# Last stage of a graph-attention and feed-forward kernel: two additions and the bias moved to accumulating transfers

### What does this kernel compute?

```python
x = x + relu(gat(layernorm(x), edges) + gnn_bias)      # x is 3125 x 1024 f32, 50,000 edges, 4 heads of 256
h = layernorm(x)
xd, wd = mx_quantize(h), mx_quantize(ffn_weight)       # blocks of 32 along a row, FP6 e2m3 grid times the block's scale
x = x + xd @ wd.T + ffn_bias                           # weight 1024 x 1024
```

### What was edited?

Tiles 0, 1 and 2 keep the old way from `acc` to x1. From tile 3 on, ScalarE scales the own rows by `self_k`, which has no softmax sum in it, and GpSimd adds them to `acc` by an accumulating transfer. ScalarE multiplies by the ratio and applies Relu in one activation for each head. GpSimd adds x from HBM by a second accumulating transfer, and VectorE's moments wait for that. The bias is broadcast once into `bias_row`, and a third accumulating transfer for each tile puts it onto the output, ahead of the linear part. The two bias matmuls of each tile are gone. TensorE multiplies tile 0 before it transposes tile 1, and tile 1 before tile 2. Stores and loads follow the new signals, and the order of each engine's queue is another:

```diff
             def load_own(t):
 
                 if t >= 2:
+                    if t - 2 < EARLY:
+                        sp.wait_ge(x1_ready, t - 1)
+                    else:
+                        sp.wait_ge(own_added, 16 * (t - 2 - EARLY + 1))
+                sp.dma_start(own_row[t % 2][:, :], d_own[t * P:(t + 1) * P, :]).then_inc(own_in[t % 2], 16)
...
+            def add_own(t):
+                pool.wait_ge(own_scaled, t + 1)
+                if t > EARLY:
+                    pool.wait_ge(own_added, 16 * (t - EARLY))
+                nc.gpsimd.dma_start(acc[:, t, :], own_row[t % 2][:, :], accum_op=ALU.add).then_inc(own_added, 16)
+            def add_x(t):
+                pool.wait_ge(mixed, t - EARLY + 1)
+                if t > EARLY:
+                    pool.wait_ge(x_added, 16 * (t - EARLY))
+                for a, b in spans(t):
+                    nc.gpsimd.dma_start(acc[a:b, t, :], x[t * P + a:t * P + b, :], accum_op=ALU.add).then_inc(x_added, 16)
+            def add_bias(t):
+                pool.wait_ge(x1_out, 16 * (t + len(spans(t))))
+                if t >= 2:
+                    pool.wait_ge(stored[t % 2], rows(t - 2, 2))
+                for a, b in spans(t):
+                    nc.gpsimd.dma_start(out[t * P + a:t * P + b, :], bias_row[a:b, :], accum_op=ALU.add).then_inc(stored[t % 2], 16)
+            def add_linear(t):
+                pool.wait_ge(stored[t % 2], rows(t, 1))
                 pool.wait_ge(lin_ready, t + 1)
                 for a, b in spans(t):
                     nc.gpsimd.dma_start(out[t * P + a:t * P + b, :], lin[t % 2][a:b, :],
...
             unscale(0)
             rescale(0)
+            add_own(3)
             unscale(1)
-            for t in range(1, TILES):
+            add_own(4)
+            add_x(3)
+            rescale(1)
+            unscale(2)
+            add_x(4)
+            add_own(5)
+            pool.wait_ge(x_in, 16 * (EARLY + 1))
+            for t in range(2, TILES):
+                rescale(t)
                 if t + 1 < TILES:
                     unscale(t + 1)
-                rescale(t)
+                if t + 3 < TILES:
+                    add_x(t + 3)
+                if t + 4 < TILES:
+                    add_own(t + 4)
+                add_bias(t - 2)
                 if t >= 3:
-                    add(t - 3)
+                    add_linear(t - 3)
...
             def moments(t):
-                dve.wait_ge(x1_ready, t + 1)
+                if t < EARLY:
+                    dve.wait_ge(x1_ready, t + 1)
+                else:
+                    dve.wait_ge(x_added, after(t))
...
             moments(2)
+            low(0)
             root(2)
-            for t in range(1, TILES + 2):
-                if 0 <= t - 2 < TILES:
+            grid(1, None)
+            scales(2)
+            moments(3)
+            root(3)
+            scales(3)
+            low(1)
+            moments(4)
+            grid(2, 4)
+            for t in range(3, TILES + 2):
+                if t >= 4:
                     low(t - 2)
-                if t + 2 < TILES:
-                    scales_and_mix(t + 1, t + 2)
-                    x1(t + 2)
-                elif t + 1 < TILES:
+                if t + 1 < TILES:
                     scales(t + 1)
                 if t + 2 < TILES:
                     moments(t + 2)
...
+            def mix(t):
+
+                act.wait_ge(own_added, 16 * (t - EARLY + 1))
+                for h in range(HEADS):
+                    cols = slice(h * C, (h + 1) * C)
+                    last = nc.scalar.activation(acc[:, t, cols], acc[:, t, cols], ACT.Relu, scale=acc_w[:, t, h:h + 1])
+                last.then_inc(mixed, 1)
...
-            for t in range(2):
-                deviation(t)
-                norm(t)
+            deviation(0)
+            norm(0)
             scale_own(2)
-            for t in range(TILES):
-                if t >= 1:
+            deviation(1)
+            scale_own(3)
+            norm(1)
+            scale_own(4)
+            high(0)
+            deviation(2)
+            norm(2)
+            mix(3)
+            mix(4)
+            deviation(3)
+            norm(3)
+            high(1)
+            scale_own(5)
+            for t in range(2, TILES):
+                if t >= 3:
                     high(t - 1)
-                if t + 3 < TILES:
-                    scale_own(t + 3)
                 if t + 2 < TILES:
                     deviation(t + 2)
                     norm(t + 2)
-                if t >= 2:
-                    linear(t - 2)
+                if t + 3 < TILES:
+                    mix(t + 3)
+                if t + 4 < TILES:
+                    scale_own(t + 4)
+                linear(t - 2)
...
-                for half in range(2):
-                    cols = slice(half * 512, (half + 1) * 512)
-                    nc.tensor.matmul(mm_ps[j][:, cols], ones3[:, :], bias3[:, cols], start=True, stop=False)
...
-            turned(0)
-            for t in range(TILES):
+            for t in range(2):
+                turned(t)
+                products(t)
+            turned(2)
+            for t in range(2, TILES):
                 if t + 1 < TILES:
                     turned(t + 1)
                 products(t)
```

More of the change, by code:

```diff
@@ L1710, in finish @@
     ident, self_num, wdT, acc, zsum, tables = (g[k] for k in ("ident", "self_num", "wdT", "acc", "zsum", "tables"))
-    xp_inverse, wd_scale, wd_inverse = g["xp_inverse"], g["wd_scale"], g["wd_inverse"]
+    xp_scale, xp_inverse, wd_inverse = g["xp_scale"], g["xp_inverse"], g["wd_inverse"]
     LAST = TILES - 1
+    EARLY = 3
     XN = 3
@@ L1728, in finish @@
         lin = [sb(f"lin{j}", [P, D]) for j in range(2)]
-        bias3 = sb("bias3", [3, D], BF16)
-        ones3 = sb("ones3", [3, P], BF16)
+        bias_row = sb("bias_row", [P, D])
+        self_k = sb("self_k", [P, TILES, HEADS])
         stats = sb("fstats", [P, 2, 6])
@@ L1740, in finish @@
         mm_ps = [ps(f"fmm_ps{j}", [P, D]) for j in range(2)]
-        bias3_in = sem("bias3_in")
-        x_in = [sem(f"fx_in{j}") for j in range(2)]
+        x_in = sem("fx_in")
+        x_added = sem("x_added")
         own_in = [sem(f"own_in{j}") for j in range(2)]
+        own_added = sem("own_added")
+        mixed = sem("mixed")
         ratios_ready = sem("ratios_ready")
@@ L1760, in finish @@
         lin_ready = sem("lin_ready")
-        x1_out = [sem(f"x1_out{j}") for j in range(2)]
+        x1_out = sem("x1_out")
         stored = [sem(f"stored{j}") for j in range(2)]
@@ L1765, in finish, with after, rows @@
         spans = lambda t: ((0, P),) if t < LAST else ((0, LAST_EVEN), (LAST_EVEN, LAST_ROWS))
+        def after(t):
+            return 16 * (t - EARLY + len(spans(t)))
+        def rows(t, n):
+            return 32 * (t // 2) + 16 * n * len(spans(t))
         @block.sync
         def _(sp):
-            def load(t):
-                if t >= 2:
-                    sp.wait_ge(x1_ready, t - 1)
-                sp.dma_start(own_row[t % 2][:, :], d_own[t * P:(t + 1) * P, :]).then_inc(own_in[t % 2], 16)
-                for a, b in spans(t):
-                    sp.dma_start(xr[t % 2][a:b, :], x[t * P + a:t * P + b, :]).then_inc(x_in[t % 2], 16)
@@ L1777, in store @@
[L1777 to L1782, removed]
-            for t in range(2):
-                load(t)
-            sp.dma_start(bias3[:, :], g["d_bias"][1:2, :, :].rearrange("o a n -> (o a) n")).then_inc(bias3_in, 16)
-            load(2)
@@ L1788, in _, with load_own @@
[L1788 to L1793, removed]
+            def load_own(t):
+                if t >= 2:
[4 more added lines that the diff above has]
+                sp.dma_start(own_row[t % 2][:, :], d_own[t * P:(t + 1) * P, :]).then_inc(own_in[t % 2], 16)
@@ new lines, in load, with store @@
+            def load(t):
+                load_own(t)
+                sp.dma_start(xr[t % 2][:, :], x[t * P:(t + 1) * P, :]).then_inc(x_in, 16)
+            def store(t):
+                if t < EARLY:
+                    sp.wait_ge(x1_ready, t + 1)
+                else:
+                    sp.wait_ge(x_added, after(t))
+                if t >= 1:
+                    sp.wait_ge(x1_out, 16 * t)
+                for a, b in spans(t):
+                    sp.dma_start(out[t * P + a:t * P + b, :], acc[a:b, t, :]).then_inc(x1_out, 16)
@@ L1795, in _ @@
+            for t in range(EARLY):
+                load(t)
+            sp.dma_start(bias_row[:, :], g["ffn_bias"].unsqueeze(0).to_broadcast([P, D])).then_inc(x_in, 16)
+            for t in range(EARLY, EARLY + 2):
+                load_own(t)
+                store(t - EARLY)
+            for t in range(EARLY + 2, TILES):
+                load_own(t)
+                store(t - EARLY)
+            for t in range(TILES - EARLY, TILES):
+                store(t)
         @block.gpsimd
@@ L1807, in rescale @@
                                         op=ALU.mult).then_inc(xq_ready, 1)
-            def add(t):
```

(42 more changed lines are left out.)

### What does the profiler show before the change?

The page is one execution under the profiler, slowest core; times in us unless marked ns, Lnnn a source line. Parts: engine busy times, 40 slices in busy tenths (PEclk is TensorE's granted clock), DMA queues, the critical chain, the costliest instruction groups (busy, mean ns, idle before and its releaser), DMA issues. The chain is left out here.

```text
span 1553.5 us, 36733 instructions
## 1 busy us (share of the span) xinstructions
PE 1385.2 (89%) x10949; PEld 961.9 (62%) x10949; DVE 1254.1 (81%) x2681; ACT 855.4 (55%) x2181; POOL 697.1 (45%) x630
## 2 busy tenths in 40 slices
PE   7997878888999867899999999999997099999997
PEld 5785444554444356788888888888886044444443
DVE  7887888888984276787888888878886899999990
ACT  3665111111234377788888888888885334434421
POOL 1002600000136078776767677767763244444441
PEclk9898999999999989999999999999999589999999
DMA  6784753442345278999898989989997546676633
GB/s 219 255 281 152 250 173 142 141 141 90 122 169 185 101 248 276 313 317 328 321 349 317 333 321 336 324 320 333 329 334 252 169 136 168 177 183 178 156 72 47
DMA packets 111652, 351.84 MB, mean 226 GB/s; under 512 B 24594, under 2 KB 24866, under 8 KB 111324
## 3 DMA queue, kind: packets, MB, share of 16 engines
q0 software_dynamic: 69504, 223.72, 44.0%
q1 hardware_dynamic: 38716, 126.30, 23.7%
q10 hardware_dynamic: 3360, 0.91, 0.3%
HBM read 307.14 MB, written 68.88 MB: 242 GB/s over the span
## 5 line engine op out<-in xcount | busy, mean ns | idle before, releaser
L1684 PE MATMUL sum_ps<-xg,wgt 128*128 128x256 f16 x5280 | 600.6, 273 | 55.2 <-DMA xg<-d_xp,tables 26.5
L1656 ACT ACTIVATE wgt<-hot,tables 128x128 f16<-128x128 f16 x1760 | 544.0, 388 | 102.9 <-DVE hot L1595 66.6
L1684 PEld LDWEIGHTS sum_ps<-xg,wgt 128*128 128x128 f16 x5280 | 500.9, 98 | 118.3 <-ACT wgt L1656 41.0
L1571 POOL DMA_INDIRECT xg<-d_xp,tables x432 | 429.6, 994 | 181.6 <-issue 138.4
L1466 PE MATMUL xp_ps<-w,xh 128*128 128x512 f16 x1200 | 283.8, 387 | 15.3 <-DMA gbias<-d_bias 8.4
L1637 DVE TENSOR_TENSOR acc<-sum_ps,acc 128x1024 f32 x220 | 269.3, 1224 | 0.0
L2053 PE MATMUL fmm_ps<-wdT,tables 128*128 128x512 f16 x1200 | 265.9, 382 | 0.0
L2053 PEld LDWEIGHTS fmm_ps<-wdT,tables 128*128 128x128 f16 x1200 | 116.0, 98 | 148.6 <-issue 14.3
L1466 PEld LDWEIGHTS xp_ps<-w,xh 128*128 128x128 f16 x1200 | 113.7, 99 | 144.3 <-issue 22.1
L1396 ACT ACTIVATE xp<-xp_ps,half_scale 128x1024 f16<-128x1024 f32 x25 | 27.9, 1114 | 294.3 <-PE xp_ps L1480 294.3
L1603 DVE TENSOR_TENSOR wgt<-hot,tables 128x512 f16<-128x512 f16 x440 | 168.4, 426 | 0.1
(11 more groups left out here) (300 smaller groups left out, 1546.5 us busy)
## 6 DMA issues: line engine op xcount, KB each, us to landing
d_xnT<-xnT SPq DMA_DIRECT2D x25, 512.0 KB, 2.9
tables<-d_lo SPq DMA_DIRECT2D x40, 320.0 KB, 3.7
d_xp<-xp SPq DMA_DIRECT2D x25, 512.0 KB, 2.6
d_own<-xp_own SPq DMA_DIRECT2D x25, 512.0 KB, 4.0
own_row<-d_own SPq DMA_DIRECT2D x25, 512.0 KB, 4.1
wdT<-in_x_dram SPq DMA_DIRECT2D x24, 512.0 KB, 4.0
xnT<-d_xnT SPq DMA_DIRECT2D x24, 512.0 KB, 5.1
xr<-in_x_dram SPq DMA_DIRECT2D x24, 512.0 KB, 5.4
```

What stands on the lines that cost most here:

```text
L1571: nc.gpsimd.indirect_dma_start(out=xg[s][u][:, :, :].rearrange("p a n -> p (a n)"), out_offset=None, in_=d_xp, in_offset=bass.IndirectOffs ...
L1656: last = nc.scalar.activation(wgt[j % WB][u][:, h, :], hot[j % TURN][u][:, :], ACT.Copy, scale=col(numT[:, h, :], u, k))
L1684: last = nc.tensor.matmul(sum_ps[s][:, h * C:(h + 1) * C], w[u][:, a * HEADS + h, :], x[u][:, b, h * C:(h + 1) * C], start=(u == 0 and h % ...
```

### What were the times without the change?

| | before |
|---|---|
| median of 3 runs | 1553.07 us (1553.05 to 1555.73) |
| profiled execution, its own time | 1555.32 us |
| its span | 1553.5 us |
| mean granted TensorE clock | 0.964 |
| busy over the whole span: PE, DVE, ACT, POOL | 89%, 81%, 55%, 45% |
| 1300 to 1400 us (last stage): PE, DVE, ACT, POOL busy | 100.00, 97.29, 40.49, 43.85 us of 100 |
| 1300 to 1400 us: DMA share, moved | 0.69, 179 GB/s |
| first matmul of products, end of the last | 1246.4, about 1545.4 us |

### What was predicted before the run?

A loop through the transfer of x was to bound each last-stage tile at 17 us instead of 11.87: 103 us over twenty periods, start some 10 more, about 13 back, so 1553 + 100; predicted 1652 us, range 1600 to 1695.

### What happened to the run time?

Change in run time: +5.1%.

The kernel after takes 1633.4 us (median of 8 runs, 1631.38 to 1635.45) against 1553.72 us before (8 runs, 1552.15 to 1556.69). The ratio is 1.0509, with a 95% interval of 1.0496 to 1.0522: slower by 80 us. The prediction was 1652 us, range 1600 to 1695.

The account below looks back on a forecast made before the run.

Parts of the forecast that it names:

- That the moments would wait for a landing: Last stage: VectorE takes the moments of tile t+2 only after x is accumulated into it; landing put at 5.5 us.
- forecast ring: Last stage, grid to grid: rescale 1.91 us, unscale 2.73 us, moments and rounding, landing 5.5 us; some 16.6 us a tile.
- The other way that was weighed: Transfers into SBUF land within about 1 us and overlap; TensorE keeps 11.5 us, total 1543 us; faster given 4%.
- The 6.4 us of moments and rounding: VectorE in the last stage: two passes of 1.22 us, five of about 0.70 us, some 0.5 us of short ones.
- The periods were to add 103 us: Last stage: twenty periods of 17 us instead of 11.87 us add 103 us.
- That the transfers are a second floor, near the ring: Last stage: two plain and four accumulating transfers per tile take 3.1 + 13.0 = 16.1 us.
- That the load would delay the landing of x: Last stage: the landing, 5.5 us before, grows under the load of the added transfers; period taken as 17 us.
- The step to 17 us: Last stage: period taken as 17 us, above the 16.6 us loop and 16.1 us transfer floor, as the landing grows.
- The start: Start of the last stage: ScalarE scales loaded rows ahead of the first high halves, costing some 10 us.
- What was to be given back: End of the last stage: the last three tiles and the bias matmuls return about 13 us.

### Why was the prediction right?

**The main cause.** The kernel became slower because x now reaches a tile by a transfer that GpSimd issues behind the rescale of an earlier tile (its multiplication by the block scales) and the unscale of another (its division by them), while VectorE takes the tile's moments, which wait for that transfer, ahead of the rounding that the next rescale waits for. That is a ring, a loop of waits that closes on itself, of 15.4 us for each tile where TensorE needed 11.9. The trace after shows its parts: 3.73 us of rescale and unscale, 5.19 us from issue to moments, 6.45 us of moments and rounding. Twenty periods of 15.41 instead of 11.97 us are 69 of the 78 us between the two profiled spans. With GpSimd's unscale out of the ring the kernel took 1602.03 us, and 1594.47 us with the bias in matmuls as well. With the accumulations of x and of the own rows ahead of the rescale it took 1597.79 us, all transfers kept. The bias transfer alone, a fourth of the accumulating ones, taken out again changed nothing (1635.55 us).

**That the moments would wait for a landing: right in kind, a little large.** The forecast ring was 16.6 us and was rounded up to 17. The landing was put at 5.5 us, from the accumulating transfer of the kernel before; its median was 5.4 us, and in the turn from 1401.34 us on 5.19 us passed from issue to moments. The other way that was weighed, landings in SBUF within about 1 us and a faster kernel, is ruled out by this. The 6.4 us of moments and rounding came out at 6.45. The term that was mis-sized is the unscale: 2.73 us in the kernel before, 1.90 us after (1300 to 1500 us):

```profile
L1821 POOL TENSOR_TENSOR tables<-tables,finv 128x1024 f32<-128x1024 f32 x13 | 24.8, 1904 | 0.0
```

Before, VectorE's sum of Relu and x, which reads two tiles in SBUF, ran beside it (one from 1356.22 to 1357.38 us, the unscale from 1356.39). After, it is gone. The Trainium skill says, in SBUF — State Buffer, Who interferes with whom, that a VectorE instruction with two SBUF inputs contends with a GpSimd instruction that reads SBUF. By that rule the unscale should get shorter once that sum is gone, and these traces agree (2.73 to 1.90 us). The periods were to add 103 us and added 69, as 17 us was 1.6 us too long and the kernel before took 11.97 us and not 11.87. That is 34 us too many. The forecast of 1652 us lay only 19 us too high because the 13 us that it expected back at the end did not come: two errors against each other, which is luck.

**That the transfers are a second floor, near the ring: right in kind, too high.** Two plain and four accumulating transfers for a tile were put at 16.1 us. Where they did fill their engines (share 1.02, accumulations ahead of the rescale) the period was 14.06 us. An accumulating transfer cost 2.8 us after (72.2% of 15.4 us, over four) and not 3.26, a plain one 1.3 us (16.3%, over two) and not 1.55. So the ring, not the floor, set the pace. The floor showed only once the ring was opened: with the bias back in matmuls and the accumulations ahead of the rescale the kernel took 1575.81 us, against 1597.79 with the new order alone. The forecast named no third limit, but in that fastest kernel ScalarE waits for the own rows to land, GpSimd's issue of x waits for ScalarE, and the next own rows follow x: 12.8 us in a turn that was read, where TensorE needs 11.9.

**That the load would delay the landing of x: wrong.** The step to 17 us supposed that x would land later with more transfers about. With the DMA share at 0.89, and at 0.75 with the bias in matmuls, its median landing was 5.4 us both times, and 5.6 us at 0.99 with x issued ahead of the unscale. In these kernels x is issued first in its turn, 10 us or more after the last accumulating transfer was issued, and those issued behind it land later (7.0, 9.1 and 11.6 us in the kernel after). With the accumulations ahead of the rescale x is issued 3 to 7 us behind the linear part's transfer, whose landing takes 9.8 us, and its own median landing was 8.4 us (share 1.02). What stood in GpSimd's queue of transfers fits these figures; the share alone does not.

**The start: right in sign and about in size.** Put at 10 us later; the products of tile 2 start 7.3 us later, of which 2.5 us were already there as the stage began (the last sum of the stage before started at 1198.82 against 1196.32 us). Tile 0 is multiplied 8.9 us earlier than before (1237.50 against 1246.35), and TensorE then stands idle 4.1 us before tile 1 and 11.0 us before the transposes of tile 3. The cause that was forecast, ScalarE scaling loaded rows ahead of the first high halves, is there: ScalarE waited 8.44 us for own rows to be loaded, the first high half followed at 1235.18 us, and VectorE had waited 5.07 us for it. But the 11.0 us are the ring already: the rescale of tile 3 waits 9.0 us for VectorE, which waits 4.84 us for x of tile 5. How the 7.3 us divide between the two was not measured. Starting early moved the idle time, and did not shorten the way to tile 2.

**What was to be given back: wrong.** The end and the bias matmuls were to return 13 us. The bias matmuls were off the path, as TensorE waited 2 to 4 us for each tile. From tile 22 to the end the kernel after took 2.2 us more, not less: TensorE's products were over 1.3 us sooner, and what follows the last of them took 11.6 us instead of 8.1.

### What carries over to other kernels?

Before an operation of an engine is replaced by a transfer, write down who issues the transfer, what stands before it in that queue, and what waits for its landing. If the landing releases work that the issuing queue itself later waits for, the sum of that ring is the new period, however idle the engines are. An accumulating transfer takes work off VectorE but put a landing of 5 us into the ring here, and issuing it ahead of its queue's waits instead of behind them gave back 36 of the 80 us. When a piece is moved out of a ring, look at what now stands behind the piece that moved with it.

### What did the runs show of the hardware?

- An accumulating transfer of 512 KB into SBUF landed 5.4 us after its issue (x from HBM). That is like the accumulating one onto the output in the kernel before (5.5 us), so having its destination in SBUF did not make it quick.
- A VectorE operation on 128x32 elements (the bound of the scales) took 0.17 us before and 1.21 us on average after, where it falls beside GpSimd's unscale and ends with it (in one turn at 1405.16 us, the unscale at 1405.11); where the transfer of x was issued between rescale and unscale it took 2.1 to 2.2 us, and the unscale 2.2 instead of 1.9. It was off the path here.
- From tile 2 on, TensorE's products of a tile took 10.5 us before and between 10.5 and 12.2 us after, where it was idle 2 to 4 us before nearly each tile and the granted clock was 0.93 on average (1350 to 1550 us) instead of 1.00. The transposes still waited for the rescale, so this cost nothing.
- The chain of the profile gives the time in which GpSimd waits for VectorE, and VectorE for a transfer, as "issue" (7.9 of each 15.4 us). Only the timeline of the other engines showed the landing in it.
